# Splitting an expert's weight preparation in the first two attention steps, with the exponential's table loaded in step 0 and one reciprocal moved

**Trace summary.** How to read it: one execution, slowest core, us unless ns; L and a number is a source line. 1 busy time by engine, 2 the same in 40 slices (tenths; PEclk the granted TensorE clock), 3 DMA queues, 4 the chain that set the end, 5 groups by cost and what they waited for, 6 DMA issues and landing times.

```text
span 447.9 us, 10071 instructions
## 1 busy us (share of the span) xinstructions
PE 354.8 (79%) x2917; PEld 296.4 (66%) x2918; DVE 285.0 (64%) x1075; ACT 278.1 (62%) x931; POOL 229.6 (51%) x250
## 2 busy tenths in 40 slices
PE   0286574999999999999999877279908999999940
PEld 0275464677777777777777556279908899998930
DVE  2849246778888888878788886655503555555524
ACT  1384455999999999999999852325503444444410
POOL 5025723777777777777775613067760344444430
PEclk9998886999999999999999996569976999999995
DMA  5716390000000000000000000011111211112108
GB/s 161 243 55 192 106 218 0 2 2 1 1 2 1 3 1 1 3 1 1 2 1 3 2 1 0 0 36 56 51 51 41 56 54 52 48 59 59 41 18 271
DMA packets 29190, 21.28 MB, mean 48 GB/s; under 512 B 4288, under 2 KB 26842, under 8 KB 29150
## 3 DMA queue, kind: packets, MB, share of 16 engines
q1 hardware_dynamic: 23392, 14.23, 12.2%
q0 software_dynamic: 2240, 4.23, 2.7%
q10 hardware_dynamic: 3518, 2.33, 1.8%
HBM read 12.95 MB, written 8.21 MB: 47 GB/s over the span
## 4 chain that ended last, share of the span: by engine, by line
PE 71%; DVE 12%; ACT 6%; DMA 4%; issue 4%; POOL 2%; ACTq 0%; POOLq 0%; DVEq 0%
PE bank L1079 54%; PE bank L1076 16%; POOL sent_rows L485 2%; ACT p_space L623 2%; DMA q_space<-in_L_cond_g_dram 1%; DMA xnT<-result_rows 1%; DVE p_space L887 1%; ACT xn L550 1%; DVE p_space L761 1%; DVE low L891 1%; DVE xn L864 1%; DMA sent_rows<-biasm_space,row_index 1%; DVE stat L738 1%; ACT pT L642 0%; DMA result_rows<-oT_space,dest_ring 0%
## 5 line engine op out<-in xcount | busy, mean ns | idle before, releaser
L454 POOL TENSOR_TENSOR p_space<-p_space,inv 128x516 f32<-128x516 f32 x64 | 66.9, 1046 | 66.5 <-DVE inv L899 66.5
L623 ACT ACTIVATE p_space<-p_space,low 128x129 f32<-128x129 f32 x256 | 98.9, 391 | 1.1 <-DVE low L891 1.1
L887 DVE SCALAR_TENSOR_TENSOR p_space<-bank,rn,biasm_space 128x129 f32<-128x129 f32 x256 | 72.1, 344 | 22.4 <-PE bank L1079 22.2
L445 POOL TENSOR_TENSOR biasm_space<-bias,madd 128x516 f32<-128x516 f32 x64 | 75.4, 1189 | 8.1 <-DVE p_space L887 8.0
L491 POOL DMA_INDIRECT result_rows<-oT_space,dest_ring x38 | 37.3, 983 | 62.3 <-DVE dest_ring L1059 62.3
L696 ACT ACTIVATE biasm_space<-bank 128x384 f32<-128x384 f32 x54 | 26.6, 492 | 56.4 <-PE bank L1076 56.4
L623 ACT ACTIVATION_READ_ACCUMULATOR p_space<-p_space,low 128x1 f32 x256 | 48.3, 189 | 0.0
L1079 PE MATMUL bank<-GH,yh 128*128 (+1 forms) x108 | 41.2, 381 | 7.5 <-DVE yl L1030 7.5
L1079 PE MATMUL bank<-DT,biasm_space 128*128 (+1 forms) x324 | 45.7, 278 | 1.3 <-ACT biasm_space L696 1.3
L1076 PE MATMUL bank<-ident,p_space 128*128 128x128 f32 (+1 forms) x272 | 45.8, 285 | 0.4 <-ACT pT L642 0.4
L891 DVE TENSOR_REDUCE low<-p_space 128x4 f32<-128x516 f32 x64 | 44.2, 691 | 2.2
(11 more groups left out here) (209 smaller groups left out, 708.7 us busy)
## 6 DMA issues: line engine op xcount, KB each, us to landing
sent_rows<-fill_row SPq DMA_DIRECT2D x1, 2470.0 KB, 14.5
q_space<-sent_rows SPq DMA_DIRECT2D x38, 65.0 KB, 1.9
xs<-in_x_dram SPq DMA_DIRECT2D x4, 256.0 KB, 7.0
bias<-bias_rows SPq DMA_DIRECT2D x1, 1024.0 KB, 5.8
xn<-result_rows SPq DMA_DIRECT2D x4, 256.0 KB, 5.2
xnT<-result_rows ACTq DMA_DIRECT2D x4, 256.0 KB, 5.9
out_dram<-xs SPq DMA_DIRECT2D x4, 256.0 KB, 2.4
o_space<-in_L_ffn_rd_dram SPq DMA_DIRECT2D x5, 176.0 KB, 3.0
```

Source lines behind the costliest of these rows:

```text
L445: nc.gpsimd.tensor_tensor(biasm[:, b % 2, heads, :], bias[:, heads, :], madd[:, b:b + 1, :].to_broadcast([P, HC, KEYS]), ALU.add).then_inc ...
L454: nc.gpsimd.tensor_tensor(v, v, spread(inv[:, b % 2, heads], KEYS), ALU.mult).then_inc(p_normed, 1)
L623: last = nc.scalar.activation(v, v, ACT.Exp, bias=low[:, b % 2, h:h + 1], accum_out=den[:, b % 2, h:h + 1])
L887: last = nc.vector.scalar_tensor_tensor(Pb[:, q, h, :], src, rn[:, q, h:h + 1], biasm[:, q, h, :], ALU.mult, ALU.add)
```

**Starting point.**

| What | Value |
|---|---|
| Time, median of 3 runs | 449.41 us (448.5 to 451.06) |
| The profiled execution | 449.6 us |
| Its span, from first to last instruction | 447.9 us |
| TensorE busy over the span | 354.8 us (79%) |
| VectorE, ScalarE, GpSimd busy | 285.0, 278.1, 229.6 us |
| TensorE's mean granted clock | 0.917 of full |

**Reference program.**

```python
xn = ln(x, g_norm)
q = l2norm(heads(xn @ Wq)) * q_scale          # 16 heads of 64
k, v = split(xn @ Wkv)                        # one key/value head, plus a null key/value
sim = q @ k.T * 8 + rel_pos_bias + mask
y = ln(softmax(sim) @ v @ Wout, g_out)
out = x + expert_shared(y) + sum over the top 2 of 7 of w[e] * expert_e(y)
# expert: (silu(h @ gate.T) * (h @ up.T)) with down, inner width 352
```

**Change tried.**

1. `expert` on TensorE and `keep_expert` on ScalarE are each cut in two functions, the up part and the across part, and `prepare` is dissolved. In step 0, TensorE does up(4) where it did all of expert 4, and across(4) and up(5) after `turn_sums`; across(5) moves to step 1, ahead of `queries(1)`. In step 1 up(6) stands after `queries(1)`, across(6) after `sum_squares`, up(7) and across(7) at the end. ScalarE and VectorE follow with their parts.
2. In step 1 VectorE's reciprocal of group 0 stands after `scores(2)` and low(6), and that of group 1 after `scores(3)`. From step 2 on the order is as it was.
3. At the end of step 0 ScalarE runs an exponential on one column of a new tile `warm` of two columns, which GpSimd fills with zeros at the start; the table load goes ahead of it.
4. In step 1 ScalarE's copies of expert 7 come after `exp(2, 1)` instead of before it.

```diff
@@ -47,7 +47,7 @@
     Y_FIRST = NB - 4
 
     CHAIN = 11
-    CONSTS = 21
+    CONSTS = 22
     MLP0_DMAS, MLP_DMAS, ROW_DMAS, SCALE_DMAS, EXPERT_DMAS = 3, 5, 4, 5, 5
 
     ICH = 3
@@ -114,6 +114,7 @@
         kdup = shared(biasm_space, 0, NB + 1, 2, DH)
         madd = sb("madd", [P, NB, KEYS])
         neg_col = sb("neg_col", [P, 1])
+        warm = sb("warm", [P, 2])
         b2r = sb("b2r", [P, H])
         nullb = sb("nullb", [P, H])
         w2_sb = sb("w2_sb", [P, H])
@@ -404,6 +405,7 @@
             nc.gpsimd.iota(dest[:, :, :], pattern=[[NB * S, TOP], [1, NB]], base=0, channel_multiplier=NB).then_inc(const_made, 1)
             nc.gpsimd.memset(row_index[:, :, :], 0).then_inc(const_made, 1)
             nc.gpsimd.memset(neg_col[:, :], NEG).then_inc(const_made, 1)
+            nc.gpsimd.memset(warm[:, :], 0.0).then_inc(const_made, 1)
             nc.gpsimd.memset(dest_ring[:, :], 0).then_inc(const_made, 1)
             nc.gpsimd.memset(tile_expert[:, :], 1).then_inc(const_made, 1)
 
@@ -503,7 +505,7 @@
 
             return 5 if e in LATE else 4
 
-        def keep_expert(act, e):
+        def keep_up(act, e):
 
             for k in range(2):
                 act.wait_ge(expert_turned, 3 * e + k + 1)
@@ -514,9 +516,15 @@
                     need(act, expert_split, 4 * (e - 1))
                     to = whole[e % 2][:, k, :]
                 nc.scalar.activation(to, bank[5 + k][:, 0:I], ACT.Copy).then_inc(expert_kept, 1)
+
+        def keep_across(act, e):
             act.wait_ge(expert_turned, 3 * e + 3)
             nc.scalar.activation(DT[:, e, :, :].rearrange("p c d -> p (c d)"), bank[down_bank(e)][0:IC, 0:ICH * P],
                                  ACT.Copy).then_inc(expert_down, 1)
+
+        def keep_expert(act, e):
+            keep_up(act, e)
+            keep_across(act, e)
 
         @block.scalar
         def _(act):
@@ -624,10 +632,6 @@
                                                         accum_out=den[:, b % 2, h:h + 1])
                         last.then_inc(exped, 1)
 
-                def prepare(k):
-                    if t < 2:
-                        keep_expert(act, LATE[2 * t + k])
-
                 def keep_pn():
                     if on(2):
                         act.wait_ge(pn_turned, t - 1)
@@ -661,19 +665,30 @@
                 exp(3, 2)
                 if t == NB + 1:
                     square_y(0)
+                if t == 1:
+                    keep_across(act, LATE[1])
                 keep_pT(1)
                 keep_q(1)
                 square_q(1)
-                prepare(0)
+                if t == 0:
+                    keep_up(act, LATE[0])
                 exp(0, 1)
+                if t == 1:
+                    keep_up(act, LATE[2])
                 keep_pT(2)
                 exp(1, 1)
                 keep_sums()
+                if t < 2:
+                    keep_across(act, LATE[2 * t])
                 keep_oT(0, 2)
                 keep_pT(3)
                 keep_pn()
-                prepare(1)
+                if t == 0:
+                    keep_up(act, LATE[1])
+                    nc.scalar.activation(warm[:, 1:2], warm[:, 0:1], ACT.Exp)
                 exp(2, 1)
+                if t == 1:
+                    keep_expert(act, LATE[3])
 
             run_steps(act, step)
 
@@ -898,11 +913,6 @@
                         heads = slice(c * HC, (c + 1) * HC)
                         nc.vector.reciprocal(inv[:, b % 2, heads], den[:, b % 2, heads]).then_inc(inv_made, 1)
 
-                def prepare(k):
-
-                    if t < 2:
-                        low_expert(LATE[2 * t + k])
-
                 def keep_y():
                     if on(3):
                         dve.wait_ge(y_made, t - 2)
@@ -930,14 +940,23 @@
                 scores(0)
                 scores(1)
                 invert(3, 2)
-                prepare(0)
+                if t == 0:
+                    low_expert(LATE[0])
                 keep_y()
-                invert(0, 1)
+                if t > 1:
+                    invert(0, 1)
                 scores(2)
-                invert(1, 1)
+                if t > 1:
+                    invert(1, 1)
+                if t == 1:
+                    low_expert(LATE[2])
+                    invert(0, 1)
                 scores(3)
+                if t == 1:
+                    invert(1, 1)
                 norms()
-                prepare(1)
+                if t < 2:
+                    low_expert(LATE[2 * t + 1])
                 invert(2, 1)
                 if t == NB + 1:
                     scale_y(0)
@@ -1080,7 +1099,7 @@
 
             pe.wait_ge(const_made, CONSTS)
 
-            def expert(n):
+            def expert_up(n):
                 p, first = n % len(graw), n == 0
                 pe.wait_ge(dma_expert[p], 16 * EXPERT_DMAS * (n // len(graw) + 1))
 
@@ -1096,6 +1115,9 @@
                         w = min(IC, I - c * IC)
                         last = turn(bank[5 + k][:, c * IC:c * IC + w], graw[p][0:w, k, c, :])
                     last.then_inc(expert_turned, 1)
+
+            def expert_across(n):
+                p, first = n % len(graw), n == 0
                 if n in LATE:
                     pe.wait_ge(expert_low, 2 * (n - LATE.start) + 1)
                 elif not first:
@@ -1104,6 +1126,10 @@
                     cols = draw[p][:, c:PAIR:2] if c < 2 else draw[p][:, PAIR:PAIR + P]
                     last = turn(bank[down_bank(n)][0:IC, c * P:(c + 1) * P], cols)
                 last.then_inc(expert_turned, 1)
+
+            def expert(n):
+                expert_up(n)
+                expert_across(n)
 
             pe.wait_ge(dma_mlp, 16 * MLP_DMAS)
             pe.wait_ge(mlp_active, 1)
@@ -1186,10 +1212,6 @@
                                       xnT[:, t * P:(t + 1) * P], True, True)
                         last.then_inc(q_made, 1)
 
-                def prepare(k):
-                    if t < 2:
-                        expert(LATE[2 * t + k])
-
                 def turn_pn():
                     if on(2):
                         pe.wait_ge(p_normed, NCH * (t - 1))
@@ -1258,19 +1280,29 @@
                 scores(0, 1)
                 scores(1, 1)
                 turn_p(1)
+                if t == 1:
+                    expert_across(LATE[1])
                 queries(1)
-                prepare(0)
+                if t < 2:
+                    expert_up(LATE[2 * t])
                 project()
                 turn_p(2)
                 mix(0, 2)
                 scores(2, 1)
                 mix(1, 2)
                 sum_squares()
+                if t == 1:
+                    expert_across(LATE[2])
                 turn_p(3)
                 scores(3, 1)
                 turn_sums()
+                if t == 0:
+                    expert_across(LATE[0])
+                if t < 2:
+                    expert_up(LATE[2 * t + 1])
+                if t == 1:
+                    expert_across(LATE[3])
                 turn_pn()
-                prepare(1)
                 mix(2, 2)
 
             run_steps(pe, step)
```

**Effect.** Run time went down by 1.1%.

The changed kernel takes 444.88 us (median of 6 runs, 443.89 to 445.42) against 449.63 (6 runs): ratio 0.989, 95% interval 0.987 to 0.991, so 4.75 us faster. The forecast was 442.0 us, with a range of 439.6 to 445.2. The profiled execution took 444.73 us, its span is 443.0.

The account below looks back on a forecast made before the run. It took a chain of waits across engines in steps 0 and 1 as the bound. Gains of 3.4 and 4.4 us, less a tail of 8.6 instead of 8.3, left 7.5: 442.0 us, range 439.6 to 445.2.

Parts of the forecast that it names:

- waits for the low parts: TensorE's waits until VectorE has read the low part of an expert's weights: from 8.6 us to under 5.
- the forecast case: Step 2 begins at half clock as before and 7.5 us is carried through: 442.0 us, 441.0 to 443.2, chance 0.46.
- the first rival: Clock falls again at about 53, costing about 2.2 us: 444.3 us, chance 0.28.
- Step 0: Up to step 1's query copy: it starts at 55.5 instead of 58.90, 3.4 us gained.
- the table's load: End of step 0 on ScalarE: of its 1.28 us, about 1.1 stays in the open before the query copy.
- First exponential: In step 1, from query copy to first exponential: start at 58.75 instead of 66.55, 4.4 us of the 7.8 gained.
- Step 2: Begins at half clock as before, after about 3.2 us of TensorE idle before across(7); the 7.5 us carries through.
- the second rival: Clock stays full through the gap at 64 to 67, step 2 paced by ScalarE: 440.3 us, chance 0.17.
- the tail from the first exponential to across(7): End of step 1: costs 8.6 us where it was 8.3; across(7) at 67.35 instead of 74.86.
- the moved reciprocals: Step 1: normalisations behind them done by about 65.5, wanted after 69; without that cover each costs about 2 us.
- the late weights: Expert 7's weights land only with the fill, up(7) waits from 63.3 to 68.8: 447.6 us, chance 0.03.
- the slower case: Clock does not come back, steps 2 and 3 run at half, 13.8 us lost: 455.9 us, chance 0.04.

Follow-up runs that it names:

- filler run: Changed kernel with 16 unread matmuls on TensorE in step 1 between up(7) and across(7): 442.45 us, ratio 0.9837.
- low(7) first: Changed kernel with VectorE's low(7) ahead of step 1's norms: 440.45 us, ratio 0.9798.
- no table: Changed kernel without the small exponential, so the table loads in front of the first real one: 444.62 us, ratio 0.9889.
- masks held: Changed kernel with step 1's second reciprocal behind the norms, and GpSimd's mask addition for group 2 held until step 0's norms are made: 442.90 us, ratio 0.9849.
- again: Changed kernel once more, unchanged: 443.53 us in one run.
- preparation filler: Changed kernel with 12 unread matmuls on TensorE in the preparation, ahead of the transposes of the keys: 443.69 us, ratio 0.9869.
- split alone: Changed kernel without the small exponential and with step 1's reciprocals in their old places: 444.42 us, ratio 0.9885.
- old reciprocals: Changed kernel with step 1's reciprocals where they were before the change: 443.97 us, ratio 0.9873.
- low(7) and filler: Changed kernel with low(7) ahead of step 1's norms and unread matmuls in TensorE's waits of steps 0 and 1: 440.89 us, ratio 0.9789.
- reciprocal late: Changed kernel with step 1's second reciprocal behind the norms: 443.27 us, ratio 0.9862.
- second profiles of both kernels: Both kernels run once more, unchanged: the kernel before 449.21 us, the changed kernel 443.53 us, one run each.

**Why the prediction was right, and what it mis-sized.**

The direction and the main mechanism were right: the split takes waits for the low parts out of step 0 and lets the first exponential start earlier. The median is in the range (five of the six executions are, the sixth took 445.42), but outside the 441.0 to 443.2 of the forecast case. It was the first rival, the early fall of the clock at 444.3, that made the range wide enough, and in the profile of the changed kernel that fall is absent; in this the range held by luck. The gain itself was forecast too large: 7.5 us for the profiled execution, where it was 4.9. By the steps of the forecast:

| Stretch | Before | Forecast | Changed kernel |
|---|---|---|---|
| Second queries of step 0 begin | 47.95 | 47.95 | 49.35 |
| From there to step 1's query copy | 10.95 | 7.55 | 7.49 |
| To the first exponential | 7.65 | 3.25 | 3.29 |
| To across(7) | 8.31 | 8.6 | 10.10 |
| To step 3's queries | 13.04 | 13.0 | 12.98 |

**Step 0.** Right to 0.06 us: none of the three waits for the low parts that are left lies in step 0. Of the table's load 1.1 us stands in the open, as forecast (queries end at 55.79, the copy starts at 56.84). **First exponential.** Right to 0.04. **Step 2.** Right in its outcome and by luck in its cause: it starts at half clock, which costs 1.5 to 1.9 us by the filler run, about the size I gave the second rival (1.8). I had laid the half clock to the idle stretch between up(7) and across(7); but the clock fell at 65.2, before that stretch began, and in the run with low(7) first it fell too, although only 1.20 us of the stretch was left.

**The term that was too small** is the tail from the first exponential to across(7): 8.6 forecast, 10.10 measured. Of the 1.5 us, 0.9 is the second norm shift behind GpSimd (1.06 instead of 0.18), which the run with the reciprocal behind the norms gives back (0.87). About 0.6 lies in across(6), which starts 3.12 behind the first exponential where I had 2.5, since VectorE entered step 1's scores 0.9 late (57.40, where 55.1 and the late start make 56.5); a first shift of 1.22 instead of 0.21 accounts for that in this profile. I had written that the moved reciprocals cost nothing because TensorE wants the normalisations late. That looked at who waits for them, and not at what GpSimd's work does to VectorE while it runs: with the old places the shift took 0.17. The prediction's own times held the overlap. It put the reciprocal at 64.2 and the normalisation behind it to 65.5, over the first norms; and it put step 0's norms at 51.7, when the mask additions run to 53.6. It also misread: it called ScalarE the next fullest engine (4.58 and 9.43), but in step 0 GpSimd is busier than any other (6.69) and in step 1 VectorE (10.97). The Trainium skill (SBUF — State Buffer, Who interferes with whom) states such a rule, that a VectorE instruction with two SBUF inputs contends with a GpSimd instruction that reads SBUF, and the later one is blocked until the first ends. The traces here agree: 1.22, 1.06, 1.01, 0.51 and 1.11 us instead of 0.17, each ending within 0.05 us of GpSimd's instruction.

**The other part** is 1.40 us ahead of the change. It is not the added constant or tile, since other kernels with both began at 47.35 to 48.3. It arises in the preparation, in two places. TensorE there, first before, then changed:

```profile
28.73 1.20 PE L1079 MATMUL bank<-wkv_sb,xnT 128*128 128x128 f32 x8
...
39.14 3.72 PE L1076 MATMUL bank<-ident,biasm_space 128*128 128x128 f32 x17 [4.19 <-DVE biasm_space L811]
```

```profile
28.65 1.91 PE L1098 MATMUL bank<-wkv_sb,xnT 128*128 128x128 f32 x8
...
39.92 3.86 PE L1095 MATMUL bank<-ident,biasm_space 128*128 128x128 f32 x17 [4.03 <-DVE biasm_space L826]
```

The eight key and value products at 28.7 take 1.91 us instead of 1.20. Where the transposes of the keys begin, 0.78 us is lost (39.92, 39.14). The half clock that the windows show from 37.9 on has no part in that, since TensorE waited for VectorE from 35.9 to 39.9. The windows give a granted clock of 1.00 at 28 to 31 in both, so it doesn't show this difference. (Eight later products take 1.06 in both kernels, so 1.91 is what half speed would give; that TensorE speeds up later in one profile than in the other is read from the durations alone.) The other 0.62 comes from 39 on: the clock is at half for 6.8 us (37.9 to 44.7) instead of 3.4 (39.25 to 42.7). The profiles of kernels with the split:

| Second queries of step 0 | Kernels | Key and value products at 28.3 to 28.7 | Half clock from a point between 52.2 and 53.5, for some 3.5 us |
|---|---|---|---|
| 47.35 to 48.28 | 7 profiles (no table 47.38, filler 47.49, masks held 47.62, again 47.70, preparation filler 47.35, split alone 48.05, old reciprocals 48.28) | 1.06 to 1.67 | in all 7 |
| 48.83 to 49.59 | 4 profiles (low(7) first 48.83, low(7) and filler 49.03, changed kernel 49.35, reciprocal late 49.59) | 1.91 in each | in none |

Seven of these profiles led to the grouping; the four after it (split alone, again, the preparation filler, low(7) with filler) fit it. It is a line drawn between 48.28 and 48.83, though. The old reciprocals have the long half clock in the preparation (6.8 us) and the fall at 53 as well, and the table load alone, without the split, has a late start (49.14), products of 1.91, and a fall at 54.5. So a late start does not in itself keep the clock up. Between the two profiles of the changed kernel, the early start gained 1.65 us and step 3's queries came only 0.96 sooner (82.25, 83.21): the early fall costs about 0.7 us there, where my first rival had 2.2 us, with a preparation that does not move. The fall is also shorter than in the kernel before, 3.5 us instead of 6.8. With like starts the gain up to step 3 is 87.61 - 82.25 = 5.36 us (second profiles of both kernels, spans 447.4 and 441.7). Why early start and early fall go together is open, and so is what decides when TensorE speeds up at 29 to 31.

**Of the rivals**, the late weights did not appear: up(7) started at 64.69, without a wait for a DMA. The clock came back at about 75.4, so the slower case did not occur.

**What to carry to other kernels.**

In a chain across engines, cut a piece of side work where the engine would wait, and put its next part behind work that is ready. Then look again for the longest wait: here one more moved call (low(7) ahead of norms that nobody wanted yet) gave 4.4 us on top of 4.75. When an instruction is moved, look at what it releases on GpSimd and which VectorE instructions with two SBUF inputs fall into that time. And read a profile's gain against a second profile with the same clock pattern before naming a part of it; compare the durations of equal instructions too, since the granted clock did not show the first difference here.

**What the runs showed of the hardware.**

- A VectorE instruction of 0.17 us on 128x16 took up to 1.22 us while GpSimd worked on 128x516 tiles in SBUF, and ended within 0.05 us of GpSimd's instruction. Between two of GpSimd's additions one VectorE instruction got through, and the next was held again (0.57 and then 1.11 in the changed kernel's second profile). Reductions (0.69) and the bias additions from PSUM (1.12 for four) kept their length under the same GpSimd work.
- TensorE's clock fell behind short waits: in the changed kernel at 65.2, with 2.30 us idle before across(6) as the last wait; with low(7) first at about 64.5, behind 2.24 us idle. The wait alone does not decide: with the reciprocal behind the norms it was 2.08 us, and the clock held until 69.1, in a wait of 3.63. At half clock eight queries took 1.91 us instead of 1.06 to 1.16. Unread matmuls in a wait brought the clock back (at 66.0 in the filler run, queries 1.06), and with the waits before across(6) and across(7) both filled (low(7) first, with filler) it was full from 60 to the end of step 2.
- The granted clock of the windows is 1.00 from 4 to 36 us in every profile, while eight key and value products at 28.3 to 28.7 took anything from 1.06 to 1.91 us.
- A clock gained in one place can be lost in another: 1.5 us of lead in step 3 was 0.13 by the last step, where the clock fell in one kernel and not in the other.
